# Two source rows of layer 2 turned on VectorE and spread through DRAM

**Profiler page.** How to read it: one execution, slowest core, us unless ns; L and a number is a source line. 1 busy time by engine, 2 the same in 40 slices (tenths; PEclk the granted TensorE clock), 3 DMA queues, 4 the chain that set the end, 5 groups by cost and what they waited for, 6 DMA issues and landing times.

```text
span 427.3 us, 6811 instructions; the slowest of 8 cores (425.6 to 427.3 us)
## 1 busy us (share of the span) xinstructions
PE 412.9 (97%) x2511; PEld 266.8 (62%) x2511; DVE 370.8 (87%) x632; ACT 311.3 (73%) x492; POOL 65.3 (15%) x78
## 2 busy tenths in 40 slices
PE   7899999999999999999999999999999999999896
PEld 6898874445545445454554554555545589989896
DVE  4899999899889999686997999988999897869794
ACT  2757569599898999968799799998799315446230
POOL 2066150200000310000000200000500003415150
PEclk9999999999999999999999999999999999999999
DMA  5960023032020222304305033222210200000011
GB/s 149 278 204 2 2 35 121 0 98 67 33 100 1 100 68 80 106 5 143 86 15 149 2 98 107 42 98 67 82 52 4 95 2 2 0 2 2 2 50 51
DMA packets 10113, 27.78 MB, mean 65 GB/s; under 512 B 2400, under 2 KB 3168, under 8 KB 10080
## 3 DMA queue, kind: packets, MB, share of 16 engines
q1 hardware_dynamic: 9936, 27.34, 21.0%
q10 hardware_dynamic: 144, 0.01, 0.0%
HBM read 26.10 MB, written 1.25 MB: 64 GB/s over the span
## 4 chain that ended last, share of the span: by engine, by line
PE 75%; DVE 13%; issue 4%; DMA 1%; ACT 1%; SPq 0%; DVEq 0%
PE ps L1650 42%; PE ps L1658 15%; PE ps L1779 6%; DVE tiles L802 5%; PE ps L1742 3%; PE ps L1541 2%; PE ps L1763 2%; PE ps L1517 1%; DVE stats L600 1%; DVE work_t L905 1%; DMA scale_row<-scales_d 1%; PE ps L1573 1%; DVE x_all L828 1%; DVE work_t L908 1%; DVE x_all L927 1%
## 5 line engine op out<-in xcount | busy, mean ns | idle before, releaser
L1650 PE MATMUL ps<-tiles,v 128*128 128x512 f32 x512 | 227.8, 595 | 0.0
L802 DVE SCALAR_TENSOR_TENSOR tiles<-r_row,batch_cols,mask_gt 128x1024 f32<-128x1024 f32 x127 | 159.2, 1286 | 20.4 <-PE ps L1650 20.3
L1650 PEld LDWEIGHTS ps<-tiles,v 128*128 128x128 f32 x512 | 94.3, 190 | 106.8 <-issue 104.1
L1658 PE MATMUL ps<-v,tiles 128*128 128x129 f32 x768 | 92.0, 277 | 2.4 <-DVE tiles L802 1.8
L1658 PEld LDWEIGHTS ps<-v,tiles 128*128 128x128 f32 x768 | 88.2, 192 | 4.6 <-issue 4.3
L1329 ACT ACTIVATE sign<-r_row,batch_cols 128x1024 bf16<-128x1024 f32 x80 | 84.9, 1137 | 0.7 <-POOL weight_part L528 0.7
L489 POOL TENSOR_TENSOR rstd<-var_eps,minus_half 128x8 f32<-128x8 f32 x8 | 17.2, 2148 | 183.5 <-DVE var_eps L611 104.9
L1779 PEld LDWEIGHTS ps<-w_heads,work_t 128*128 128x128 f32 x256 | 30.7, 192 | 10.5 <-issue 9.5
L802 DVE SCALAR_TENSOR_TENSOR tiles<-r_row,q,mask_gt 128x1024 f32<-128x1024 f32 x28 | 36.2, 1313 | 0.5
L1364 ACT ACTIVATE z<-ps 128x1024 f32<-128x1024 f32 x15 | 15.3, 1020 | 25.8 <-issue 25.6
L1779 PE MATMUL ps<-w_heads,work_t 128*128 128x128 f32 x256 | 31.8, 277 | 1.5 <-DVE work_t L908 1.1
(11 more groups left out here) (183 smaller groups left out, 387.2 us busy)
## 6 DMA issues: line engine op xcount, KB each, us to landing
scale_row<-scales_d SPq DMA_DIRECT2D x16, 512.0 KB, 4.1
r_row<-row_exps_d SPq DMA_DIRECT2D x15, 512.0 KB, 5.0
tiles<-adj_t_in SPq DMA_DIRECT2D x7, 512.0 KB, 12.2
h_t<-row_exps_d SPq DMA_DIRECT2D x6, 512.0 KB, 6.8
scales_d<-scale_t SPq DMA_DIRECT2D x64, 1.0 KB
out<-x_all SPq DMA_DIRECT2D x4, 256.0 KB, 2.0
off<-w_out_in SPq DMA_DIRECT2D x1, 640.0 KB, 12.4
x_all<-x_in SPq DMA_DIRECT2D x2, 256.0 KB, 4.3
```

Source lines behind the costliest of these rows:

```text
L802: nc.vector.scalar_tensor_tensor(tiles[:, k, :], r_row[:, m % ROWS, :], q_j, mask[:, k, :], ALU.max, ALU.mult).then_inc(tile_ready, 1)
L1650: last = nc.tensor.matmul(acc_t(m, half), v[:, m % 2, k, 0:D], tiles[:, k, half * HALF:(half + 1) * HALF], start=(k == 0), stop=(k == T - 1))
L1658: last = nc.tensor.matmul(acc(m, it, 0, V1), tiles[:, k, it * P:(it + 1) * P], v[:, m % 2, k, 0:V1], start=new_bank, stop=(k == T - 1), sk ...
```

**Old kernel.**

| | before |
|---|---|
| median of 3 runs | 429.57 us (429.48 to 431.53) |
| profiled execution, its own time | 429.22 us |
| span of its slowest core | 427.3 us |
| TensorE matmul busy | 412.9 us (97%) |
| VectorE busy | 370.8 us (87%) |
| ScalarE busy | 311.3 us (73%) |
| DMA, mean over the span | 65 GB/s |
| matmuls of the masked maps' tiles, L1658 | 92.0 us in all |
| granted TensorE clock of the cores | 0.999 to 1.000 |

**Reference program.**

```
h = maximum(layernorm(x), 0)
Wh = einsum('bnc,dc->bnd', h, W)
f1, f2 = Wh @ a1, Wh @ a2
e = leaky_relu(f1[:, :, None] + f2[:, None, :], 0.2)
e = where(adj > 0, e, -9e15)
x = x + elu(softmax(e) @ Wh)
```

**Change tried.** For `l2_a` and `l2_b` the transpositions on TensorE and the copies on ScalarE are gone. VectorE turns `r_col` in blocks of 32 x 32, four small DMA stores write the pieces to DRAM, and once all four are done one DMA spreads the row over 128 partitions. `r_col` is widened to 32 columns and set to zero first. The first tile of these two maps is no longer made in two halves. VectorE makes two tiles of `l2_b` ahead of finishing `l2_a` instead of four, and four after it instead of two. The rows of layers 0 and 3 stay as they were.

```diff
+SPREAD_ROWS = (LAST_HEAD + 1, LAST_HEAD + 2)
...
-        q, r_col = sb("q", [P, 2, T]), sb("r_col", [P, 2, T])
+        q, r_col = sb("q", [P, 2, T]), sb("r_col", [P, 2, SQ])
+        row_turned = sb("row_turned", [P, SQ])
...
-            return m <= FIRST_HEAD or m > LAST_HEAD
+            return m <= FIRST_HEAD or m > SPREAD_ROWS[-1]
...
+            def spread_map_row(m):
+
+                i = SPREAD_ROWS.index(m)
+                sp.wait_ge(map_row_turned, i + 1)
+                for quad in range(QUADS):
+                    sp.dma_start(map_rows_d[i, :, quad * SQ:(quad + 1) * SQ],
+                                 row_turned[quad * SQ:quad * SQ + T, :]).then_inc(map_row_out, 16)
+                sp.wait_ge(map_row_out, 16 * QUADS * (i + 1))
+                wait_row_free(sp, m)
+                row = map_rows_d[i:i + 1].rearrange("o t p -> o (t p)")
+                sp.dma_start(r_row[:, m % ROWS, :], row.to_broadcast([P, N])).then_inc(map_row_in[i], 16)
...
+                if m == LAST_HEAD - 1:
+                    spread_map_row(LAST_HEAD + 1)
                 spread_scale(m)
...
+            spread_map_row(LAST_HEAD + 2)
...
+            def turn_map_row(m):
+
+                i = SPREAD_ROWS.index(m)
+                dve.wait_ge(r_col_ready, masked_index(m) + 1)
+                wait_for(dve, map_row_out, 16 * QUADS * i)
+                nc.vector.transpose(row_turned[:], r_col[:, m % 2]).then_inc(map_row_turned, 1)
...
+                    if m == LAST_HEAD and k == 1:
+                        turn_map_row(LAST_HEAD + 1)
...
             tile(l2_a, 7)
+            turn_map_row(l2_b)
             late_factor(l2_b)
-            for k in range(4):
+            for k in range(2):
                 tile(l2_b, k)
             finish_masked(l2_a)
-            for k in (4, 5):
+            for k in range(2, 6):
                 tile(l2_b, k)
             for half in range(2):
                 elu(0, half)
                 half_norm(3, 0, half)
...
-                if m == LAST_HEAD - 1:
-                    copy_row(LAST_HEAD + 1)
...
-            copy_row(l2_b)
...
-                        if m == LAST_HEAD - 1:
-                            source_row(LAST_HEAD + 1)
...
-            source_row(l2_b)
```

More of the change, by code:

```diff
@@ L246, in gat_stack @@
         row_exps_d = nc.dram_tensor("row_exps_d", (B, 2, H, N), FP32, kind="Internal").ap()
+        map_rows_d = nc.dram_tensor("map_rows_d", (len(SPREAD_ROWS), T, P), FP32, kind="Internal").ap()
         scales_d = nc.dram_tensor("scales_d", (B * H, T, P), FP32, kind="Internal").ap()
@@ L324, in gat_stack @@
         row_exps_out, row_in = sem("row_exps_out"), [sem(f"row_in{i}") for i in range(ROWS)]
+        map_row_turned, map_row_out = sem("map_row_turned"), sem("map_row_out")
+        map_row_in = [sem(f"map_row_in{i}") for i in range(len(SPREAD_ROWS))]
         scale_out, scale_in = sem("scale_out"), [sem(f"scale_in{i}") for i in range(2)]
         ident_zero, ident_made, scale_zero = sem("ident_zero"), sem("ident_made"), sem("scale_zero")
+        r_col_zero = sem("r_col_zero")
         consts_made, dmax_ready, dmaxes_ready = sem("consts_made"), sem("dmax_ready"), sem("dmaxes_ready")
@@ L376, in row_step @@
         def row_step(m):
-            return m + 1 if m <= FIRST_HEAD else m + 2 - HEAD_MAPS
+            return m + 1 if m <= FIRST_HEAD else m - HEAD_MAPS
         def wait_row(eng, m):
-            if FIRST_HEAD < m <= LAST_HEAD:
+            if m in SPREAD_ROWS:
+                eng.wait_ge(map_row_in[SPREAD_ROWS.index(m)], 16)
+            elif FIRST_HEAD < m <= LAST_HEAD:
                 eng.wait_ge(row_in[m % ROWS], 16 * ((m - FIRST_HEAD - 1) // ROWS + 1))
@@ L536, in _ @@
             pool.wait_ge(ident_made, 1)
+            nc.gpsimd.memset(r_col[:], 0.0).then_inc(r_col_zero, 1)
             nc.gpsimd.memset(scale[:], 0.0).then_inc(scale_zero, 1)
@@ L1229, in exps @@
                     act.wait_ge(consts_made, 1)
+                    act.wait_ge(r_col_zero, 1)
                 wait_for(act, tile_used, T * (FIRST_HEAD if m == LAST_HEAD + 1 else m - 1))
-                nc.scalar.activation(r_col[:, par, :], top[:], ACT.Exp, bias=bias_down[:],
+                nc.scalar.activation(r_col[:, par, 0:T], top[:], ACT.Exp, bias=bias_down[:],
                                      scale=RISE).then_inc(r_col_ready, 1)
@@ L1923, in _ @@
                             pe.wait_ge(dmax_ready, 3)
-                        if m == LAST_HEAD - 1:
-                            pe.wait_ge(row_ready, 2 * row_step(m + 2))
                         project(m - 1)
@@ L1939, in _ @@
             products(l2_a, 2)
-            pe.wait_ge(row_ready, 2 * row_step(l2_a))
             pe.wait_ge(tanh_ready, 2 * HEAD_MAPS)
@@ L1959, in _ @@
                 if k == 3:
-                    pe.wait_ge(row_ready, 2 * row_step(l2_b))
+                    pe.wait_ge(dmax_ready, masked_index(l2_b) + 1)
                     turn_half(3, 0, 0)
```

**After the run.** New time over old: 1.0086, so slower.

| | before | after |
|---|---|---|
| median time | 429.57 us (7 runs) | 433.30 us (7 runs) |
| ratio | | 1.0086, 95% interval 1.0069 to 1.0102 |
| span of the profiled slowest core | 427.3 us (core 7) | 430.9 us (core 0) |
| TensorE matmul busy | 412.9 us | 413.0 us |
| VectorE busy | 370.8 us | 369.7 us |

What follows compares the result with a forecast made beforehand. TensorE is busy nearly without a break, but a loop of VectorE and TensorE at the layer boundary sets the end. A delay of 5.0 less 0.7, 4.3 us, on 429.57 gives 433.9 us, range 431.6 to 436.0.

Steps and rivals of the forecast that it cites:

- What delays VectorE's finish, ELU and norms at the layer boundary delays the end: At the layer boundary: TensorE's second turn, at 375.81, starts right behind VectorE's norm, so delaying that VectorE work delays the end.
- The row of `l2_b` is on the path, that of `l2_a` is not: In layer 2: the row of l2_a comes early enough through DRAM, that of l2_b comes late, at about 365.7.
- It lands about 6.6 us after the turn: Row of l2_b: from turn's end at 359.06, 2.68 us to the load's issue and 3.9 us to landing.
- The ELU starts 5.0 us later: VectorE after l2_b's row: six tiles and the reciprocals put the ELU at 373.8 instead of 368.85, 5.0 us later.
- The 1.04 us of transpositions of `l2_a` bring 0.7 us: TensorE at l2_a: 1.04 us of transpositions go; 0.7 us credited, since the waiting VectorE is itself full soon after.
- The 1.04 us of transpositions of `l2_b` bring nothing: TensorE at l2_b: the second 1.04 us of transpositions taken away is lost in a wait.
- TensorE waits for the norm: Layer boundary: TensorE multiplies four tiles of l2_b from 367, is through at about 375 and waits as well.
- Nothing later gives it back: After the ELU: norm, values, maxima and layer 3's row hang on it in turn, so none of the 5.0 us returns.
- Two tiles ahead instead of four: VectorE at l2_b: after the row, two tiles (2.6 us), the reciprocals (0.3) and four more tiles (5.2) precede the ELU.

**Why the prediction was right.**

The prediction was 433.9 us, slower, and the kernel took 433.3 us (ratio 1.0086, 1.0069 to 1.0102). The main cause is that the source row of `l2_b` comes too late: from VectorE's turn of the column to the row on all partitions it takes four small stores, their landing, and a spreading load, 5.9 us on the slowest core, with VectorE idle. With that row alone made by TensorE and ScalarE again (and four tiles ahead, the first in two halves) the kernel took 428.74 us against 428.64 us of the kernel before, ratio 1.0002. With four tiles ahead and both rows through DRAM the loss stayed (ratio 1.0089). With the turn put one tile earlier and nothing else changed, 1.3 of the 3.7 us came back.

Point by point:

- **What delays VectorE's finish, ELU and norms at the layer boundary delays the end.** Right. Before, the chain that set the end ran through TensorE there, but VectorE's norm ended only some 0.1 us before TensorE was free for its second turn (375.75 and 375.84 us), so there was no slack to take up a late row. In the changed kernel the chain runs through the row's stores and load, VectorE's tiles, the ELU and the norm.
- **The row of `l2_b` is on the path, that of `l2_a` is not.** Right. That of `l2_b` is turned when it is needed; that of `l2_a` was turned at 315.5 us and used at 330.0.
- **It lands about 6.6 us after the turn.** The same road of the scales in the trace of before gave 2.68 us to the load's issue and 3.9 us to its landing. On the slowest core it took 2.2 and 3.7 us, 5.9 in all; over the eight cores 5.8 to 7.2 us.
- **The ELU starts 5.0 us later.** This term was mis-sized. The stretch from the column maximum of `l2_b` to the ELU grew by 3.4 us on the slowest core and by 3.3 to 4.7 us over all. Half of the miss is the row: the prediction had its first tile 6.0 us late, and it was 5.2 (8.73 us behind that maximum, 3.52 before). The other half is the work from there to the ELU, six tiles and the reciprocals, which the prediction set at 8.1 us with tiles at 1.3 us each. It took 7.38 us with tiles at 1.2. In the trace of before it had taken 9.15, of which 1.08 us was a wait for TensorE's last sums of `l2_a` that is now over before the row comes; and three tiles took 4.02 us there, 1.34 each, beside GpSimd's work, against 1.21 each now.
- **The 1.04 us of transpositions of `l2_a` bring 0.7 us.** The stretch from 305 to 356 us became 1.0 us shorter on seven of eight cores. But with this part of the change alone the kernel was not faster (428.74 us against 428.64), though the stretch was 1.0 us shorter on all eight cores there too. Over all executions of that kernel the mean span of a core was 425.7 us against 426.1, while the slowest core, which sets the time, had 426.8 us in both, as the cores lay further apart. So the 0.7 us credited does not show in a time.
- **The 1.04 us of transpositions of `l2_b` bring nothing.** Right: TensorE waits 1.15 us for the first tile of `l2_b` on the slowest core.
- **TensorE waits for the norm.** Right, for 2.22 us. What follows from it was missing in the sum: on cores 0, 1, 5 and 6 the granted clock fell to 0.50 after the waits, and the next turn came 0.7 to 1.0 us later than on the four cores where it stayed at 1.00. The slowest core was one of those, with a span of 430.9 us, but cores 3, 4 and 7 had 430.5 us at full clock, as their rows came later. Another execution took 433.30 us, the median, with its slowest core at a clock of 0.999. The clock adds to the time of single cores and is not the main part of the loss. TensorE: Matmul & The Clock Gate of the Trainium skill (Part 1, What's actually happening) says that idleness throttles the array to 1.2 GHz and that the window in which it is judged runs free of the kernel. The trace agrees that the length of a wait alone does not decide: cores 3 and 7 waited longer for the first tile (2.3 and 2.4 us against 1.15) and as long for the norm (2.2 us), and their clock stayed at 1.00.
- **Nothing later gives it back.** Nearly right: from the second turn to the end it is 48.76 us on the slowest core against 49.06, so 0.3 us come back.
- **Two tiles ahead instead of four.** The sum counted four tiles behind the finish as if their place mattered only through their number, and this held: with four ahead again in the changed kernel the ratio was 1.0089 against 1.0086.

So 1.6 us too much in the ELU's delay stands against 0.9 us of clock on the slowest core and 0.6 us by which that core came to this part later than the slowest core of before. The shorter stretch of `l2_a` (1.0 us, where 0.7 was credited) and the 0.3 us at the end take 0.6 off again. The mechanism and the direction were right; that the total came within 0.6 us is partly luck, as the errors of the terms cancel.

The DMA road is two completions one behind the other. On the slowest core SyncE issues the four stores one after another, the fourth 1.0 us after the turn's end; it lands 1.2 us later, and only then is the load issued, which takes 3.7 us. DMA: Bandwidth & Descriptors of the Trainium skill (Anatomy of one DMA — SWDGE (gpsimd) path) puts some 2 us of fixed cost on a DMA issued from GpSimd, most of it the receipt from the memory written. Here SyncE issues them, and the last store of 1 KB, at 1.2 us, stays below that figure.

**What to carry to other kernels.**

A trip through DRAM takes work from the compute engines but puts two landings, here 5.8 to 7.2 us, between a value and its use. Before making such a swap, measure in the trace how long ahead the value exists: the first row had 14 us and the trip cost nothing, the second had none, and the kernel became 3.7 us slower. Where engine busy times stay the same and the kernel gets slower, compare stretches between the same instructions on all cores.

**What the runs showed of the hardware that was not expected.**

- The granted clock fell to 0.50 after TensorE waits of 1.15 and 2.22 us on the slowest core, with some 7 us of work between them, and on three cores more. Four transpositions on the slowest core then took 1.09 us in place of 0.60. On two other cores, with waits of 2.3 and 2.2 and of 2.4 and 2.2 us, it stayed at 1.00. Before, with waits under 1 us in that part, the clock stayed at 1.00.
- The same trip took 5.8 to 7.2 us on the eight cores of one execution. With 50 matmuls more in TensorE's program it took 8.0 to 9.5 us from the turn's end to the first tile, for which no cause was found.
- A stretch of 50 us of this kernel before is equal on all eight cores to 0.01 us (49.83 to 49.84 us), and so are those behind it to 0.02 us, while the spans differ by 1.7 us; what differs came before it.
- VectorE and GpSimd were slower side by side. In the kernel before, three tiles took 4.02 us, 1.34 each, while the same GpSimd operation took 1.45 us that takes 0.61 us in the changed kernel, where VectorE stands idle; the tiles take 1.21 us each once GpSimd is done. The lines are two of the kernel before and one of the changed kernel:

```profile
361.03 4.02 DVE L802 SCALAR_TENSOR_TENSOR tiles<-r_row,q,mask_gt 128x1024 f32<-128x1024 f32 x3
361.37 1.45 POOL L504 TENSOR_SCALAR mean_step<-mean_high,not_first 128x128 f32<-128x128 bf16 x1
...
359.96 0.61 POOL L529 TENSOR_SCALAR mean_step<-mean_high,not_first 128x128 f32<-128x128 bf16 x1
```
